# Four reorderings in a two-attention, two-FFN block: load order, expert loads, position chunks, row order before the searches

### What does this kernel compute?

```python
x = x + attention_a(layernorm(x))   # 16 heads of 64; q, k, v and out projections; no softmax: q @ (k.T @ v) * scale
x = x + ffn(layernorm(x))           # 8 experts 128 -> 512 -> 128, top-1 routing, capacity 320 tokens an expert
x = x + attention_b(layernorm(x))   # 4 indexer heads score the keys, each row keeps its best 32; 16 heads of 8, rotary
x = x + ffn(layernorm(x))           # the same experts again

def route(tokens, router_w):
    probs = softmax(tokens @ router_w.T)
    e, p = argmax(probs), max(probs)
    # within each expert the tokens are ranked by p; a token of rank >= capacity falls back to expert 0
```

### What was edited?

- SyncE issues the four loads of x first, then Wq and Wk, then Wo and Wv. TensorE and ScalarE take the work of the first attention in another order: the transposes of the first rows, AT, the gram matrix and the halves of batch 0, then C, M of batch 0 and its projection, then batch 1. The transposes of the weights of the second attention and of the router come after the projections. GpSimd's zero fill of two buffers waits for the first normalization.
- The loads of the overflow groups alternate with those of the experts proper (`LOADS`).
- `RANKED` has six chunks of tiles in place of five.
- After the first FFN all four groups of rows are added and normalized before the rotation begins, ScalarE's square roots and TensorE's transposes move with them, the early indexer logits and the first three keys come earlier in their engines' programs, and the late rotary steps on GpSimd start three units later.

Cut to its core. Left out: the plan of the banks (the same order once more), `product`, `transpose_wo` and `products` (the bodies of the loops that go), a second `after_act` ahead of M for C and ahead of the logits for the small weights, and an argument of `ffn` for transposes already done.

```diff
 FC = FF // P
-RANKED = [(0, 2), (2, 4), (4, 8), (8, 12), (12, 16)]
+RANKED = [(0, 2), (2, 4), (4, 6), (6, 9), (9, 12), (12, 16)]
...
 ROW = D + 1
+LOADS = [g for k in range(len(EGROUPS) - TAIL) for g in ([TAIL + k, k] if k < TAIL else [TAIL + k])]
 FILL_A = 20
...
-LATE_STEPS = 14
+LATE_STEPS, LATE_FROM = 14, 3
...
@@ -496,12 +505,11 @@
         @block.sync
         def _(sp):
             xt = x.rearrange("b (t p) d -> p (b t) d", p=P)
-            sp.dma_start(X[:, 0:4, :], xt[:, 0:4, :]).then_inc(x_loaded[0], 16)
-            sp.dma_start(wa[3].rearrange("p c d -> p (c d)"), Wo_a).then_inc(wa_loaded[3], 16)
+            for g in range(GROUPS):
+                sp.dma_start(X[:, 4 * g:4 * g + 4, :], xt[:, 4 * g:4 * g + 4, :]).then_inc(x_loaded[g], 16)
             for i in (0, 1):
                 sp.dma_start(wa[i], (Wq_a, Wk_a)[i].rearrange("(c p) d -> p c d", p=P)).then_inc(wa_loaded[i], 16)
-            for g in range(1, GROUPS):
-                sp.dma_start(X[:, 4 * g:4 * g + 4, :], xt[:, 4 * g:4 * g + 4, :]).then_inc(x_loaded[g], 16)
+            sp.dma_start(wa[3].rearrange("p c d -> p (c d)"), Wo_a).then_inc(wa_loaded[3], 16)
             sp.dma_start(wa[2], Wv_a.rearrange("(c p) d -> p c d", p=P)).then_inc(wa_loaded[2], 16)
             for i, w in enumerate((W_Iq, W_Ik, W_q, W_k, W_v, W_gv, W_go, W_o)):
                 sp.dma_start(wb[:, i, :], w).then_inc(small_loaded, 16)
@@ -526,7 +534,7 @@
             def ffn_io(f):
 
                 sp.wait_ge(scattered, 16 * TILES * (f + 1))
-                for g in [*range(TAIL, len(EGROUPS)), *range(TAIL)]:
+                for g in LOADS:
                     e, s0, rows = EGROUPS[g]
                     j, full = ETILE[g], sum(r == P for r in rows)
                     sp.dma_start(XGI[:, j:j + full, :], XS[f][s0:s0 + full * P, :].rearrange("(j p) d -> p j d", p=P)
@@ -642,6 +650,7 @@
             settle()
             pool.sem_inc(consts_set, 1)
             step(pool.iota(XNI[:, :, :].bitcast(I32)[:, :, D], [[P, TILES]], base=0, channel_multiplier=1))
+            pool.wait_ge(xn_ready, TILES)
             step(pool.memset(fill_a, 0.0))
             step(pool.memset(fill_b, 0.0))
             settle()
...
@@ -655,7 +664,6 @@
             for i in range(2):
                 step(pool.memset(mh[i][:, :, :], 0.0))
                 step(pool.memset(KD[i][:, :, :], 0.0))
-            pool.wait_ge(xn_ready, TILES)
             step(pool.memset(arena[:, 9920:14016], 0.0))
             step(pool.memset(arena[:, 14016:16064], MINUS_ONES))
             settle()
...
             third_part(0)
+            key(0)
             third_part(1)
-            key(0)
             third_part(2)
             key(1)
             third_part(3)
+            key(2)
             for t in range(TILES):
                 gated_value(t)
 
             for j in range(NU + LAG_MAX):
                 if 0 <= j - LAG_BIAS < NU:
                     bias(j - LAG_BIAS)
-                for n in share(range(len(LATE)), LATE_STEPS, j):
+                for n in share(range(len(LATE)), LATE_STEPS, j - LATE_FROM):
                     late_rope(n)
                 if 0 <= j - LAG_MAX < NU:
                     max_parts(j - LAG_MAX)
-                if j + AHEAD < NU:
+                if AHEAD0 <= j + AHEAD < NU:
                     key(j + AHEAD)
             pool.wait_ge(bias_ready, NU)
             pool.wait_ge(st_ready, KB_BASE[NU])
...
                     act.copy(big[:, 2, 512 * i:512 * i + 512], PS[:, k, :]).then_inc(act_freed, 1)
+                    if b == 1 and i == 1:
+                        deviations(1, 1)
 
             def mixed(b):
...
 
+            act.wait_ge(consts_set, 1)
+            deviations(0, 0)
+            deviations(0, 1)
+            transposed(0, 0)
+            deviations(0, 2)
+            deviations(0, 3)
+            product("AT", 0, 0)
+            product("AT", 0, 1)
+            product("AT", 0, 2)
+            product("AT", 0, 3)
+            transposed(0, 1)
             gram(0)
+            for i in range(2):
+                k = bk.read(act, f"woT{i}")
+                act.copy(wo_t[:, 4 * i:4 * i + 4, :], PS[:, k, :].rearrange("p (a d) -> p a d", d=P)).then_inc(act_freed, 1)
             halves(0)
+            for i in range(4):
+                product("C", 1, i)
+            transposed(0, 2)
+            transposed(0, 3)
+            mixed(0)
             gram(1)
-            weights_b()
-            mixed(0)
+            deviations(1, 0)
             halves(1)
-            deviations(1, 0)
-            deviations(1, 1)
             mixed(1)
             transposed(1, 0)
             transposed(1, 1)
             deviations(1, 2)
+            weights_b()
             deviations(1, 3)
             transposed(1, 2)
             transposed(1, 3)
...
             deviations(2, 1)
             transposed(2, 1)
+            deviations(2, 2)
             indexer_rows(0)
             indexer_rows(1)
-            deviations(2, 2)
+            deviations(2, 3)
             transposed(2, 2)
+            transposed(2, 3)
             first_part(0)
             first_part(1)
             second_part(0)
-            deviations(2, 3)
-            transposed(2, 3)
+            early_expk(0)
             first_part(2)
             second_part(1)
-            early_expk(0)
             early_expk(1)
             first_part(3)
             second_part(2)
             second_part(3)
+            early_expk(2)
             for t in range(TILES):
                 gates(t)
             act.wait_ge(sg_ready, 3 * TILES)
             act.sem_inc(act_freed, 3)
-            early_expk(2)
...
@@ -1215,25 +1224,42 @@
                     ins = mm(PS[:, k, P * a:P * a + P], XNT[:, P * t:P * t + P], M[:, g // 2, :])
                 ins.then_inc(ps_ready, 1)
 
+            pe.wait_ge(consts_set, 1)
+            transposes(0, 0)
+            pe.wait_ge(wa_loaded[0], 16)
+            pe.wait_ge(wa_loaded[1], 16)
+            products("AT", wa[1], wa[0])
+            transposes(0, 1)
             gram(0)
+            transpose_wo()
             halves(0)
+            pe.wait_ge(wa_loaded[2], 16)
+
+            after_act("woT1")
+            products("C", wa[2], wo_t)
+            transposes(0, 2)
+            transposes(0, 3)
+            mixed(0)
             gram(1)
-            weights_b()
-            mixed(0)
-            halves(1)
             project(0)
             project(1)
+            halves(1)
             mixed(1)
             project(2)
             project(3)
-
-            def ffn(f, k_ln):
+            transposes(1, 0)
+            transposes(1, 1)
+            weights_b()
+
+            def ffn(f, k_ln, done):
                 for g in range(GROUPS + 1):
-                    if g < GROUPS:
+                    if done <= g < GROUPS:
                         transposes(k_ln, g)
                     if g == 0:
                         k = bk.fill(pe, ("logits", f))
                         continue
+                    if f == 0:
+                        after_act("small")
                     after_act(("xT", k_ln, g - 1))
                     for t in range(4 * g - 4, 4 * g):
                         ins = mm(PS[:, k, EXPERTS * t:EXPERTS * t + EXPERTS], XNT[:, P * t:P * t + P], rwT[:, :])
...
             rope(0)
+            transposes(2, 3)
             rope(1)
-            transposes(2, 3)
+            early_logits(0)
             rope(2)
-            early_logits(0)
             early_logits(1)
             rope(3)
+            early_logits(2)
             for t in range(TILES):
                 k = bk.fill(pe, ("vg", t))
                 mm(PS[:, k, 0:384], XNT[:, P * t:P * t + P], wbT[:, 4:7, :]).then_inc(ps_ready, 1)
-            early_logits(2)
             indexer_rows(2)
             indexer_rows(3)
             for i in range(NR, 2 * NR):
...
             ffn(0)
-            experts_back(0, 0)
-            experts_back(0, 1)
-            experts_back(0, 2)
+            for g in range(GROUPS):
+                experts_back(0, g)
...
             rest(0)
-            experts_back(0, 3)
             rotate(2)
```

More of the change, by code:

```diff
@@ L353, in hybrid_block @@
         bk = Banks(ps_ready, {"act": act_freed, "dve": dve_freed})
-        PREP = ["woT0", "woT1"] + [f"AT{i}" for i in range(4)] + [f"C{i}" for i in range(4)]
-        for k in PREP:
-            bk.add(k, "act")
         def plan_xt(k):
@@ L386, in plan_ffn @@
                     bk.add(("gx", f, TAIL), "dve")
-        plan_xt(0)
+        bk.add(("xT", 0, 0), "act")
+        for i in range(4):
+            bk.add(f"AT{i}", "act")
+        bk.add(("xT", 0, 1), "act")
         bk.add(("G", 0), "act")
+        for k in ("woT0", "woT1"):
+            bk.add(k, "act")
         for i in range(4):
             bk.add(("U", 0, i), "act")
+        for i in range(4):
+            bk.add(f"C{i}", "act")
+        bk.add(("xT", 0, 2), "act")
+        bk.add(("xT", 0, 3), "act")
+        bk.add(("M", 0), "act")
```

(40 more changed lines are left out.)

### What does the profiler show before the change?

The page is one execution under the profiler, slowest core; times in us unless marked ns, Lnnn a source line. Parts: engine busy times, 40 slices in busy tenths (PEclk is TensorE's granted clock), DMA queues, the critical chain, the costliest instruction groups (busy, mean ns, idle before and its releaser), DMA issues. The chain is left out here.

```text
span 880.7 us, 17790 instructions
## 1 busy us (share of the span) xinstructions
PE 674.9 (77%) x5818; PEld 377.6 (43%) x5818; DVE 646.8 (73%) x1926; ACT 485.8 (55%) x1020; POOL 444.4 (50%) x799
## 2 busy tenths in 40 slices
PE   5953496378698898898898898898898898631991
PEld 4752273133244344444444444444444444621660
DVE  4268131478799999999999999999989993584221
ACT  4337042248476676676676676676675775352240
POOL 6205377027888866545545545555455450025473
PEclk9965698689899899999999999999998999655896
DMA  8700411437100090030030120120120004101414
GB/s 256 305 1 28 121 54 43 122 98 183 31 1 2 7 251 1 7 73 1 18 61 2 28 51 2 28 51 2 45 35 1 3 1 138 56 10 50 118 48 121
DMA packets 48753, 54.04 MB, mean 61 GB/s; under 512 B 4996, under 2 KB 37812, under 8 KB 48404
## 3 DMA queue, kind: packets, MB, share of 16 engines
q1 hardware_dynamic: 45268, 46.37, 19.3%
q0 software_dynamic: 3392, 6.51, 2.3%
HBM read 27.52 MB, written 19.84 MB: 54 GB/s over the span
## 5 line engine op out<-in xcount | busy, mean ns | idle before, releaser
L1759 DVE MAX8 top<-W1s 128x8 f32<-128x1024 f32 (+7 forms) x256 | 194.3, 759 | 12.4 <-POOLq L769 3.7
L1070 ACT ACTIVATE W2s<-PS 128x512 f32<-128x512 f32 x288 | 169.1, 596 | 58.1 <-PE PS L1132 55.2
L1761 DVE MATCH_REPLACE8 W1s<-top,W1s 128x1024 f32<-128x1024 f32 (+7 forms) x256 | 190.0, 742 | 0.0
L1132 PE MATMUL PS<-arena 128*128 128x256 bf16 (+7 forms) x896 | 186.3, 288 | 1.8 <-DMA arena<-in_L_attn_a_W_k_dram 1.6
L1774 DVE CUSTOM_DVE_ANT_0 larger<-PS,GAIN 128x512 bf16<-128x512 f32 (+7 forms) x256 | 108.6, 447 | 25.6 <-PE PS L1132 18.8
L1132 PE MATMUL PS<-W2s,VA 128*9 128x128 f32 x2304 | 112.9, 279 | 12.3 <-ACT W2s L1070 11.2
L1132 PE MATMUL PS<-ident_b,BIAS 128*128 128x512 bf16 x288 | 114.2, 397 | 2.3 <-ACT W2s L1070 2.0
L1078 ACT ACTIVATE GAIN<-PS 128x512 f32<-128x512 f32 (+4 forms) x176 | 91.4, 519 | 36.2 <-PE PS L1132 21.0
L1132 PEld LDWEIGHTS PS<-arena 128*128 128x128 bf16 (+1 forms) x896 | 88.5, 112 | 50.6 <-issue 7.6
L684 POOL DMA_INDIRECT BACK<-arena x74 | 70.5, 952 | 48.4 <-DMA arena<-XS 26.4
L803 POOL CAST mh<-mx 128x4 bf16<-128x4 f32 x64 | 13.0, 203 | 139.0 <-DVE mx L1774 138.8
(11 more groups left out here) (200 smaller groups left out, 1170.7 us busy)
## 6 DMA issues: line engine op xcount, KB each, us to landing
arena<-stacks SPq DMA_DIRECT2D x32, 192.0 KB
W1s<-in_L_ffn_W_dram SPq DMA_DIRECT2D x2, 2048.0 KB, 9.1
big<-big SPq DMA_DIRECT2D x32, 128.0 KB, 2.3
stacks<-arena SPq DMA_DIRECT2D x8, 384.0 KB, 2.6
XS<-arena SPq DMA_DIRECT2D x2, 1290.0 KB, 13.3
XNI<-BACK SPq DMA_DIRECT2D x8, 256.0 KB, 3.7
stacks<-arena SPq DMA_DIRECT2D x8, 256.0 KB, 2.9
arena<-XS SPq DMA_DIRECT2D x14, 129.0 KB, 2.4
```

The source lines that it names most:

```text
L1070: act.activation(PROB[n % 4], PS[:, 4 + n % 2, :], ACT.Exp, scale=HD ** -0.5).then_inc(prob_ready, 1)
L1132: return pe.matmul(out_, lhsT, rhs, start=start, stop=stop, skip_group_check=True)
L1759: dve.max(top8[:, :], kv).then_inc(top_step, 1)
L1761: dve.match_replace(kv, top8[:, :], kv, TAKEN).then_inc(top_step, 1)
```

### How long did it take before?

| | before |
|---|---|
| median of 3 runs | 884.91 us (882.2 to 885.39) |
| profiled execution | 883.15 us, its span 880.7 us |
| busy: TensorE / VectorE / ScalarE / GpSimd | 77% / 73% / 55% / 50% |

### What was expected?

Outside the searches, which stay bound by VectorE, one chain runs from stage to stage and GpSimd bounds the FFN's way back. The terms 9 + 5 + 7 + 2 + 9 + 2 = 34 us gave 851 us, between 842 and 865.

### Did it help?

New time over old: 0.9708, so faster.

| | before | after |
|---|---|---|
| median | 884.17 us (882.2 to 885.39, 4 runs) | 858.43 us (857.83 to 860.55, 4 runs) |
| ratio, 95% interval | | 0.9708 [0.9682, 0.9733] |
| profiled execution | 883.15 us, span 880.7 us | 858.43 us, span 856.6 us |

The kernel is 25.7 us faster. This is the page of the kernel after: its span and the busy time of each engine, then the tenths of busy time in 40 slices and the granted clock.

The account below looks back on a forecast made before the run.

Parts of the forecast that it names:

- Rows first: Between first FFN and searches: normalizing four groups in a row, then rotations without a hole, starts the first search 9 us earlier.
- Third key: At the third unit's first search: the key, ready earlier, takes most of VectorE's 3.25 us wait at 221.36: 2 us.
- The danger I named for the slower end: In the searches: late rotary steps on busy GpSimd cost fourteen units 3 us each, about 893 us; slower 0.02.
- Finer chunks: In both FFNs: the 3.13 us wait at 80.12 shortens, but the next chunk then waits: 1 us for each FFN.
- Alternating loads: GpSimd's scatters back in the FFNs: starting earlier instead of waiting for overflow rows saves 5 us, then 7 us.
- the start at 824.06 becomes about 816: 7 us less: Second FFN: GpSimd's way back starts at about 816 instead of 824.06, claimed to save 7 us.
- First attention: Start of the kernel: x landing first and the new order bring first projection near 26 us, routing about 9 us earlier.

### Why was the prediction right in its outcome, and where it was wrong?

**The main cause of the 25.7 us.** VectorE bounds the stretch between the first FFN and the searches, with 27 us of work, and had 12.9 us of holes in it. With all rows normalized first, and the third group's square root ahead of ScalarE's four copies of indexer rows, 4.0 us of holes remain: 40.29 us became 31.38, and 8.9 us of the gain arise there. The searches keep their pace and carry it to the end. With this part undone alone, together with the earlier keys and the later rotary steps that belong to it, the kernel took 872.39 us, 14.0 us more than the changed kernel's 858.43: the first search came 7.7 us later after the first addition, and another 4.4 us were lost by the third unit, which waited 4.49 us for its key. With the third group's square root alone put behind the four copies it took 862.48 us.

**Rows first: said 9 us, measured 8.9 between the two kernels and 7.7 when undone alone.** The reading of the holes and of the order in which they close was right. One is left: the fourth group's square root still stands behind the four copies, and VectorE waits 1.90 us for it.

**Third key: said 2 us, measured 3.1 at the third unit, and 2.6 more up to the 17th.** The wait of 3.25 us for the key was read rightly, but I stopped there. With GpSimd's order alone put back the kernel took 861.24 us, and its trace lost 1.9 us by the third unit and 2.5 us by the fourth, counted from the first search, and nothing behind it: the key stood behind two late rotary steps that waited 3.59 us for ScalarE's copies. The other 1.2 us at the third unit go with the new orders of ScalarE and TensorE. The danger I named for the slower end, that the late rotary steps cost 3 us in each of fourteen units, was absent: between the fourth and the 17th unit the kernel wins 1.9 us more. That these are GpSimd's doing is not shown; its order put back loses none of them.

**Finer chunks: said 1 us an FFN, measured 0.9 and 0.75.** That is from the router logits to the last scatter out; this part was not run alone, so the cause is argued from the shorter waits.

**Alternating loads: said 5 and 7 us, measured 3.1 and 2.9 in the traces; undone alone, the kernel took 863.72 us, 5.3 us more, and 3.2 and 2.7 us by its trace.** The mechanism was right: GpSimd starts 7 to 8 us sooner and then follows the experts. For the first FFN I let it end with three scatters after the last rows; the distance from the copy of the last rows to the last scatter fell from 8.07 to 4.02 us, 4.1 and not 5, and the experts' own stage was 0.9 us longer. For the second FFN the step that failed is "the start at 824.06 becomes about 816: 7 us less". An earlier start counts only until the last expert's rows are the bound. They were copied at 861.92 us and GpSimd ended its queue at 869.14, so only 7.22 less the 3.99 us that the last three scatters need anyway, 3.2 us, could be had.

**First attention: said 9 us, measured 1.8.** This is the step that failed most: "following the new order with the old durations I get the first projection near 26 us and the routing about 9 us earlier". The first projected rows came at 31.23 us. In the working behind that sentence I charged too little to TensorE: the 32 records of 3.84 us that sum the heads are one batch, 16 matmuls of f32 with two records each, and I took half of that, as I did for the halves U and the gram matrix. In TensorE's timeline of the kernel before:

```profile
29.20 3.84 PE L1132 MATMUL PS<-big 128*128 128x128 f32 x32
```

At full price TensorE has work in 30.7 of the 32.3 us from the products to the last projection, at a granted clock of 1.00, so a new order can only take out the idle time and what is moved behind. The idle time fell from 3.9 to 1.6 us; the work only from 31.1 to 30.7, since the transposes of the second attention's weights went out and those of Wo came in. That makes 2.7 us, and the later arrival of Wk took 1.2 of them back. Windows of both kernels from the first product to the last projection:

```profile
core 0: us, PE busy (x) PEld busy (x) DVE busy (x) ACT busy (x) POOL busy (x), PEclk, DMA share, GB/s
9.28:44.30 35.02, 31.09 (x239) 26.02 (x240) 14.99 (x73) 15.05 (x39) 11.16 (x8) 1.00 0.78 286
...
10.50:42.80 32.30, 30.68 (x231) 25.50 (x231) 10.60 (x49) 13.08 (x28) 15.82 (x14) 1.00 0.83 306
```

Batch 0 came 6.2 us earlier and batch 1 1.8, and the router needs both. With the first attention's order alone put back the kernel took 860.05 us, 1.6 us more, which is within what sets of runs differ by; in its trace the rows of batch 1 came 1.6 us later too. With half the heads left out, 3.6 us of TensorE's work, the rows of batch 1 came 3.3 us earlier: it is TensorE's work that bounds this stage.

**The sum.** 34 us said, 25.7 measured by the medians and 24.1 by the spans of the two traces. The misses are 7 us in the first attention and 6 us in the loads, against 4 to 5 us more than said in the searches. That the total came closer than its largest terms is in part luck: the misses have opposite signs. The tail gave 0.8 us back: from the last scatter to the end it takes 12.3 us after and 11.6 before, since the last rows of the gather landed later.

**Open.** The kernel with the rows-first part alone undone was 1.9 us quicker from the first addition to the 17th unit (176.2 us) than the kernel before (178.1), and none of the other three parts changes the program there. Both reach the third unit 62.1 us after the first addition; the difference arises behind it, in VectorE's waits (7.4 and 9.1 us up to the 17th unit). TensorE's granted clock from the third to the fourth unit was 0.86 with that part undone and 0.73 in the kernel before, and over the last five units before the 17th 1.00 and 0.96. That the clock made the waits fits these numbers and is not shown by a run. What wins the changed kernel its 1.9 us behind the fourth unit was not found either. The experts' stage was 0.9 and 0.3 us longer in the kernel after than before (52.29 and 52.50 us from the last scatter out to the copy of the last rows), but with the overflow loads last again it took 51.94 and 52.68 us, so the alternating loads don't explain it.

### What carries over to other kernels?

Where one engine has most of the work of a stretch, list the holes in its row and what ends each, and look for small instructions of other engines that stand behind long ones: a square root of 0.30 us cost 3.1 us by its place. Before forecasting a gain from a new order, add up the bound engine's work between two fixed events; no order beats that sum, and an event that needs two batches comes with the second. An earlier start of an engine that waits for another is worth at most the distance between the last input and its last output, less what it needs for that input.

### What was not expected of the hardware?

TensorE's clock fell from 1.00 to 0.50 at the end of the first attention at a different moment in runs of one and the same program up to there: the logits reached VectorE 11.1 us after the first rows of batch 1 in the kernel after (41.89 to 53.02) and 13.5 us after them in the run with the third group's square root put back behind four copies (42.10 to 55.55); the three other runs with the same program up to there took 11.3, 11.3 and 11.8 us. With half the heads left out of M the distance was 13.5 us too (38.62 to 52.08). A gain ahead of such a stretch can be given back in it, and single traces differ there by 2.3 us for no reason in the program.
